# Output projection, two norms and the integer layer of a transformer kernel as one block over groups of four tiles

## The edit

The four blocks become one, `project_and_mlp`. Each norm is done for four tiles at a time by the class `Spread`, which the attention block uses already; the engines' programs interleave the groups by hand. The int8 weights are loaded by ScalarE's queue right behind the projection's loads, and widened between two groups. The inverses of the attention's sums use the PSUM banks of gate and up; the projection's results and the transposes use the four banks of the down projection. The split of the input reads the transposes straight from PSUM, by half groups; the copy `xT` is gone. The result is normed, added and stored by groups while later groups are computed, one store for each tile. `Spread`, not changed:

The diff, cut to its core:

```diff
-def normalise(nc, tag, x, xT=None, ident=None, dt=None, res=None, out=None):
+def normalise(nc, tag, x, xT=None, ident=None, dt=None, res=None):
...
-def project_rows(nc, tag, o_rows, w, of_head, y, norm):
...
-def int8_mlp(nc, xT, wg, wu, wdn, sg, su, sd, y, norm):
...
+class Quantised:
...
+    def load(self, eng, a):
+        eng.dma_start(self.raw[:, 0], a["w_gate"].rearrange("(k p) n -> p k n", p=P)).then_inc(self.g_loaded, 16)
+        eng.dma_start(self.raw[:, 1], a["w_up"].rearrange("(k p) n -> p k n", p=P)).then_inc(self.u_loaded, 16)
+        eng.dma_start(self.rawd[:], a["w_down"].rearrange("(k p) n -> p k n", p=P)).then_inc(self.d_loaded, 16)
+        eng.dma_start(self.s[:, 0], a["s_gate"].rearrange("(c p) -> p c", p=P), allow_slow_non_contiguous=True
+                      ).then_inc(self.s_loaded, 16)
+        eng.dma_start(self.s[:, 1], a["s_up"].rearrange("(c p) -> p c", p=P), allow_slow_non_contiguous=True
+                      ).then_inc(self.s_loaded, 16)
+        eng.dma_start(self.sd[:], a["s_down"][0:1, :].broadcast_to([P, D])).then_inc(self.s_loaded, 16)
+    def widen(self, dve):
+        nc = self.nc
+        for i, loaded in enumerate((self.g_loaded, self.u_loaded)):
+            dve.wait_ge(loaded, 16)
+            nc.vector.tensor_copy(self.w[:, i], self.raw[:, i].bitcast(I8)).then_inc(self.widened, 1)
+        dve.wait_ge(self.s_loaded, 48)
+        nc.vector.tensor_scalar(self.half[:], self.s[:, 0], 0.5, None, ALU.mult).then_inc(self.scales, 1)
+        nc.vector.scalar_tensor_tensor(out=self.both[:], in0=self.s[:, 0], scalar=0.5, in1=self.s[:, 1],
+                                       op0=ALU.mult, op1=ALU.mult).then_inc(self.scales, 1)
+    def widen_down(self, pool):
+        pool.wait_ge(self.d_loaded, 16)
+        self.nc.gpsimd.tensor_copy(self.wd[:], self.rawd[:].bitcast(I8)).then_inc(self.down_widened, 1)
...
+def project_and_mlp(nc, o_rows, a, xf, y, ident, out):
...
         gu = c.ps("gu", [P, 2, 2, 512], F32)
         dn = c.ps("dn", [P, 4, 512], F32)
+        inverse, acc = gu, dn[:, 0:2]
+        turned = dn[:, 2:4].rearrange("p s (k i n) -> p s k i n", k=KC, n=P)
...
         @block.sync
...
+            for p in range(T):
+                sp.wait_ge(added, p + 1)
+                sp.dma_start(tokens_out[:, tile_at(p), :], xf[:, tile_at(p), :]).then_inc(out_stored, 16)
+            sp.wait_ge(out_stored, 16 * T)
 
 
         @block.tensor
...
+            def project_o(n):
+                pe.wait_ge(divided, n + 1)
+                for p in tiles(n):
+                    if p >= 2:
+                        pe.wait_ge(y1_made, p - 1)
+                    for k in range(KC):
+                        last = nc.tensor.matmul(acc[:, p % 2, 0:D], o[:, n, k, p % GT * P:(p % GT + 1) * P], wo[:, k, :],
+                                                start=(k == 0), stop=(k == KC - 1))
+                    last.then_inc(acc_ready, 1)
+
+            def turn_x(g):
+                for h in (2 * g, 2 * g + 1):
+                    pe.wait_ge(xn_ready, 2 * (h + 1))
+                    if h >= 2:
+                        pe.wait_ge(remains, h - 1)
+                    for k in range(KC):
+                        for i in range(2):
+                            last = nc.tensor.transpose(turned[:, h % 2, k, i, :], xn[:, 2 * h + i, k * P:(k + 1) * P], ident[:])
+                    last.then_inc(x_turned, 1)
...
             def project(g, i):
                 n = GT * g + i
                 pe.wait_ge(fused, FC * (g + 1))
+                if n == 0:
+                    pe.wait_ge(weights.down_widened, 1)
+                    pe.wait_ge(y1_made, T)
+                if n == 2:
+                    pe.wait_ge(remains, 2 * NG)
...
+            pe.wait_ge(head_loaded, 16)
+            spread_inverses(0)
+            spread_inverses(1)
+            pe.wait_ge(wo_loaded, 16)
+            project_o(0)
+            spread_inverses(2)
+            project_o(1)
+            spread_inverses(3)
+            project_o(2)
+            project_o(3)
+            turn_x(0)
+            for g in range(1, NG):
+                gate_up(0, 2 * g - 2)
+                gate_up(0, 2 * g - 1)
+                turn_x(g)
+            gate_up(0, FC - 2)
+            gate_up(0, FC - 1)
...
         @block.gpsimd
+            nc.gpsimd.memset(power[:], 0.5).then_inc(power_set, 1)
+            weights.widen_down(pool)
+            pool.wait_ge(power_set, 1)
+            of_o.root(pool, 0, power)
+            for g in range(1, NG):
+                of_o.root(pool, g, power)
+                of_x.root(pool, g - 1, power)
+            of_x.root(pool, NG - 1, power)
             wipe(pool)
+            for g in range(NG):
+                of_y.root(pool, g, power)
 
         @block.scalar
...
+            def round_high(g):
+                for h in (2 * g, 2 * g + 1):
+                    act.wait_ge(x_turned, h + 1)
+                    nc.scalar.copy(xs[:, 0, :, pair(h)], turned[:, h % 2].rearrange("p k i n -> p k (i n)")).then_inc(high, 1)
+
+            def round_middle(g):
+                act.wait_ge(remains, 2 * (g + 1))
+                nc.scalar.copy(xs[:, 1, :, tokens(g)], rest[:, g % 2]).then_inc(middle, 1)
...
+            weights.load(act, a)
+            copy_y(0)
+            copy_y(1)
+            norm_y(0)
+            copy_y(2)
+            norm_y(1)
+            norm_x(0)
+            copy_y(3)
+            round_high(0)
+            round_middle(0)
+            norm_y(2)
+            norm_x(1)
+            tanh(0)
+            norm_y(3)
+            tanh(1)
+            round_high(1)
+            round_middle(1)
+            norm_x(2)
+            tanh(2)
+            tanh(3)
+            round_high(2)
+            round_middle(2)
+            norm_x(3)
+            tanh(4)
+            tanh(5)
+            round_high(3)
+            round_middle(3)
+            for n in range(6, FC * NG):
+                tanh(n)
+                if n % FC == 4 and n // FC >= 2:
+                    normalise_y(n // FC - 2)
+            normalise_y(NG - 2)
+            normalise_y(NG - 1)
 
         @block.vector
...
+            def count_o(g):
+                for p in tiles(g):
+                    dve.wait_ge(y1_made, p + 1)
+                    of_o.count(p, y1[:, p, :])
+                of_o.spread(dve, g)
+
+            def residual_x(g):
+                for p in tiles(g):
+                    dve.wait_ge(y1_normed, p + 1)
+                    nc.vector.tensor_tensor(out=xf[:, tile_at(p), :], in0=xf[:, tile_at(p), :], in1=y1[:, p, :],
+                                            op=ALU.add).then_inc(x_added, 1)
+                    if p % GT:
+                        dve.wait_ge(x_added, p)
+                        of_x.count(p - 1, xf[:, tile_at(p - 1), :])
+                p = GT * (g + 1) - 1
+                dve.wait_ge(x_added, p + 1)
+                of_x.count(p, xf[:, tile_at(p), :])
+                of_x.spread(dve, g)
...
+            divide(0)
+            divide(1)
+            count_o(0)
+            divide(2)
+            of_o.invert(dve, 0)
+            weights.widen(dve)
+            count_o(1)
+            residual_x(0)
+            divide(3)
+            of_o.invert(dve, 1)
+            of_x.invert(dve, 0)
+            count_o(2)
+            residual_x(1)
+            less_high(0)
+            of_o.invert(dve, 2)
+            less_middle(0)
+            of_x.invert(dve, 1)
+            count_o(3)
+            residual_x(2)
+            silu(0)
+            of_o.invert(dve, 3)
+            silu(1)
+            less_high(1)
+            of_x.invert(dve, 2)
+            less_middle(1)
+            residual_x(3)
+            silu(2)
+            silu(3)
+            less_high(2)
+            less_middle(2)
+            of_x.invert(dve, 3)
+            silu(4)
+            silu(5)
+            less_high(3)
+            less_middle(3)
+            silu(6)
+            silu(7)
...
+                        count(n - 1)
+                    if g and i == 0:
+                        of_y.spread(dve, g - 1)
+                    if g and i == 1:
+                        of_y.invert(dve, g - 1)
+                    if g and i == 3:
+                        residual(g - 1)
+            count(T - 1)
+            of_y.spread(dve, NG - 1)
+            of_y.invert(dve, NG - 1)
+            residual(NG - 1)
...
-        norm = Norm(nc, Core(nc, ctx, "res"), False)
-        forget_attention(nc, a, x1, xf, y, norm, out_rows, chosen, q1_rows, k1_rows, ident_f, ident_b, mask)
-        with ExitStack() as layer:
-            xT = Core(nc, layer, "m1").sb("xT", [P, KC, B * S], F32)
-            normalise(nc, "n3", xf, xT, ident_f, F32, res=(xf, y, norm))
-            retire()
-            norm.signals()
-            int8_mlp(nc, xT, a["w_gate"], a["w_up"], a["w_down"], a["s_gate"], a["s_up"], a["s_down"], y, norm)
-            normalise(nc, "r3", xf, res=(xf, y, norm), out=out)
```

(124 more changed lines are left out.)

83 lines of the change are left out of this document (23 added, 60 removed).

## The computation

```python
def _layernorm(x, axis=-1, eps=1e-05):
    m = jnp.mean(x, axis=axis, keepdims=True)
    v = jnp.var(x, axis=axis, keepdims=True)
    return (x - m) / jnp.sqrt(v + eps)
...
        return o @ Wo.T                                   # end of _L1_attn_ref
...
    def _L1_ffn_ref(x, w_gate, w_up, w_down, s_gate, s_up, s_down):
        def _qmatmul(x, w_int8, scale):
            y = jnp.einsum('bsh,ho->bso', x, w_int8.astype(x.dtype))
            return y * scale
        gate = jax.nn.silu(_qmatmul(x, w_gate, s_gate))   # 256 -> 1024
        up = _qmatmul(x, w_up, s_up)
        fuse = gate * up
        return _qmatmul(fuse, w_down, s_down)             # 1024 -> 256
...
    x = x + _layernorm(_L1_attn_ref(_layernorm(x, axis=-1), ...), axis=-1)
    x = x + _layernorm(_L1_ffn_ref(_layernorm(x, axis=-1), ...), axis=-1)
    return x
```

## The kernel as it stood

| what | value |
|---|---|
| time, median of 3 (lowest to highest) | 1643.47 us (1643.35 to 1645.5) |
| the profiled execution: its time, its span | 1642.51 us, 1640.8 us |
| TensorE (PE) busy | 1184.4 us, 72% |
| VectorE (DVE) busy | 1180.0 us, 72% |
| ScalarE (ACT) busy | 900.1 us, 55% |
| GpSimd (POOL) busy | 423.0 us, 26% |

### Profiler output for the unedited kernel

The page is one execution under the profiler, slowest core; times in us unless marked ns, Lnnn a source line. Parts: engine busy times, 40 slices in busy tenths (PEclk is TensorE's granted clock), DMA queues, the critical chain, the costliest instruction groups (busy, mean ns, idle before and its releaser), DMA issues. The chain is left out here.

```text
span 1640.8 us, 26458 instructions
## 1 busy us (share of the span) xinstructions
PE 1184.4 (72%) x7733; PEld 575.1 (35%) x7733; DVE 1180.0 (72%) x3554; ACT 900.1 (55%) x1763; POOL 423.0 (26%) x570
## 2 busy tenths in 40 slices
PE   2465555565541599993557999999999999739994
PEld 1112212121121366662334333333333333324664
DVE  4799999999966644444846888888888887366443
ACT  2688988988853244332553556566566666243112
POOL 0212122122112677774300122221222212010000
PEclk9655555555555699997788999999999999768998
DMA  1346666656534422225425111111111110300001
GB/s 58 93 102 126 134 103 124 133 106 122 109 66 132 107 77 78 78 78 162 132 97 176 36 43 59 47 51 54 45 59 47 51 53 27 74 11 13 1 1 52
DMA packets 224779, 127.84 MB, mean 78 GB/s; under 512 B 168278, under 2 KB 204246, under 8 KB 224382
## 3 DMA queue, kind: packets, MB, share of 16 engines
q1 hardware_dynamic: 208398, 101.22, 25.3%
q0 software_dynamic: 6320, 15.54, 3.0%
q10 hardware_dynamic: 9920, 9.37, 2.2%
HBM read 54.51 MB, written 37.62 MB: 56 GB/s over the span
## 5 line engine op out<-in xcount | busy, mean ns | idle before, releaser
L1889 ACT ACTIVATE qkv_made<-qkv_lower 128x1024 f32<-128x1024 f32 (+3 forms) x256 | 212.5, 865 | 126.4 <-PE qkv_lower L1712 126.3
L2055 DVE CUSTOM_DVE_ANT_0 all_y<-qkv_upper,all_mask 128x128 bf16<-128x128 f32 (+3 forms) x512 | 238.8, 486 | 31.5 <-PE qkv_upper L1677 27.0
L1712 PE MATMUL qkv_lower<-all_y,l_k 128*128 128x384 bf16 (+3 forms) x768 | 235.7, 329 | 25.0 <-ACT qkv_made L1889 23.5
L1677 PE MATMUL qkv_upper<-l_k,all_y 128*128 128x512 bf16 (+3 forms) x768 | 235.7, 329 | 18.7 <-DVE all_y L2076 8.8
L1936 POOL TENSOR_SCALAR_AFFINE_SELECT qkv_made<-qkv_made 128x256 f32<-128x256 f32 x256 | 102.5, 406 | 459.8 <-ACT qkv_made L1889 383.8
L527 PE MATMUL a_sc<-a_k,a_q 16*128 16x512 bf16 (+3 forms) x384 | 167.2, 504 | 56.7 <-DVE a_mx L673 49.4
L576 ACT ACTIVATE a_rows<-a_rows 128x128 bf16<-128x128 bf16 (+7 forms) x256 | 173.4, 677 | 63.1 <-DVE a_rows L683 59.0
L673 DVE CUSTOM_DVE_ANT_0 a_rows<-a_sc,all_mask 128x128 bf16<-128x128 f32 (+7 forms) x256 | 192.9, 754 | 17.8 <-PE a_sc L527 16.8
L2059 DVE TENSOR_REDUCE qkv_mx<-qkv_upper 128x1 f32<-128x512 f32 x256 | 176.0, 688 | 39.3 <-PE qkv_upper L1677 39.3
L1731 PE MATMUL qkv_upper<-qkv_made,qkv_v_heads 128*32 128x384 f32 (+3 forms) x1920 | 176.6, 431 | 0.0
L585 ACT ACTIVATE a_unread<-a_rows 128x128 bf16<-128x128 bf16 (+7 forms) x256 | 170.7, 667 | 0.0
(11 more groups left out here) (253 smaller groups left out, 1932.5 us busy)
## 6 DMA issues: line engine op xcount, KB each, us to landing
qkv_made<-out_rows SPq DMA_DIRECT2D x16, 512.0 KB, 8.0
l_k<-k_rows SPq DMA_DIRECT2D x64, 128.0 KB
o_rows<-qkv_made SPq DMA_DIRECT2D x32, 256.0 KB, 2.0
all_y<-q_rows SPq DMA_DIRECT2D x128, 48.0 KB
a_turned_sb<-a_rows SPq DMA_TRANSPOSE x256, 2.6
a_raw<-in_gate ACTq DMA_DIRECT2D x16, 224.0 KB, 3.3
a_raw<-in_up ACTq DMA_DIRECT2D x16, 224.0 KB, 4.1
ride_wd<-in_down SPq DMA_DIRECT2D x1, 3584.0 KB, 17.2
```

The source lines that it names most:

```text
L1677: nc.tensor.matmul(row[:, n % SLOTS, 0:w], q_sb[:, u % RING, POS[qb] * P:(POS[qb] + 1) * P], k_sb[:, u % RING, h, lo:lo + w], start=True, ...
L1712: last = nc.tensor.matmul(st[:, n % 2, to + first:to + end], k_sb[:, u % RING, h, kb * P:(kb + 1) * P], q_sb[:, u % RING, first:end], star ...
L1889: nc.scalar.activation(probs[:, n % GR, lo:hi], st[:, n % 2, lo:hi], ACT.Exp).then_inc(exp_done, 1)
L2055: nc.vector.tensor_tensor_reduce(out=passed[:, n % SLOTS, 0:w], in0=tile[:, 0:w], in1=mask[:, at:at + w], scale=1.0, scalar=-3e38, op0=ALU ...
```

## A guess before measuring

Two whole-batch norms were taken to hold TensorE before the first gate, TensorE to set the pace for 141 us, then a third norm. Head 11 us plus end 9: 1643.5 - 20 = about 1624 us, range 1613 to 1634.

## Measured

The edit saved 1.5% of the run time.

The kernel after takes 1620.56 us (median of 7 runs, 1616.97 to 1621.28), the kernel before, timed beside it, 1645.25 us (8 runs). The ratio is 0.9846, with a 95% interval of 0.9835 to 0.9857: 24.7 us faster by the medians. The profiled execution spans 1616.9 us where before it was 1640.8.

A forecast was written before the change was run, and what follows sets the result against it.

The forecast's parts named there:

- The first gate earlier by 27 us, at about 1452: Head of the last part: the first gate matmul starts once four tiles pass both norms, about 1452, 27 us earlier.
- TensorE mostly waits in the 57.9 us before its first gate: Kernel before, second division to first gate matmul (1421.2 to 1479.1): TensorE mostly waits for two whole-batch norms.
- 16 us given back: First eight chunks: sharing VectorE with remaining norms, splits and eight silus makes TensorE wait, perhaps lose clock; costs 16 us.
- Net 11 us at the head: Head: first gate 27 us earlier, less 16 us given back in the first eight chunks, leaves 11 us gained.
- 9 us at the end: After the last result: only four tiles left to root, norm, add and store, about 11 us instead of 20.5.
- The way to the other side: In-order programs end the eighth chunk some 15 us later, eating the end's 9 us: about 1649 us; slower had 0.04.

## Review

### Why the prediction was right, and where its terms were off

The forecast was 1624 us, 20 us less, with a range of 1613 to 1634; measured were 1620.56 us, 24.7 us less. The main cause of the gain is the grouping by four tiles, in two places. At the head it lets TensorE start the integer layer's first eight chunks while the later groups are still normed: with the norms over all 16 tiles and the transposes copied first, the last block took 13.6 us more of the 23.7 that the change saved there. At the end it leaves four tiles instead of sixteen behind the last result: with only the last norm and the stores over all tiles again the block took 8.1 us more. With both undone, what was left of the change (one block, weights loaded early) took 0.998 of the time before, 1.8 us of the block.

- **The first gate earlier by 27 us, at about 1452.** Measured 29.2 us, at 1449.85. The order on VectorE was read rightly: the widening, a division and the second group's statistics and residual stand ahead of the first group there. The forecast gave no lengths for the single steps, so which of them was 2.2 us too long is not known. It also left out a wait on TensorE: the first group's tiles were normed at 1442.8, but their transposes stand behind the last group's projection, which had waited 2.6 us for ScalarE (to 1443.1), and began at 1444.9.
- **TensorE mostly waits in the 57.9 us before its first gate.** This reading was off: it was busy for 27.5 us of them. The wait for the two norms was 23.9 us, and 6.3 more went to the split. The row of the kernel before, with the wait in brackets:

```profile
...
1465.69 6.22 PE L261 MATMUL n_turned<-all_ident_f,n_xn 128*128 128x128 f32 x28 [23.86 <-DVE n_xn L185]
...
```

  No term of the forecast's sum rests on it.
- **16 us given back, because TensorE waits among the first eight chunks and may lose clock.** This term was the one most off: measured 12.4 us. No sum stood behind the 16, so that it came within 4 us is partly luck. It has three parts, in rows of the kernel after, one of which, the transposes, the forecast did not name. The waits of TensorE in that stretch, by the waits view (waiting instruction, what it waited for: us in total, times, longest):

```profile
PE last_gu L2140 <- DVE last_fuse L2327: 5.3, 4, 3.1
PE last_gu L2140 <- DVE last_xs L2316: 3.9, 1, 3.9
PE last_dn L2127 <- ACT last_xn L2214: 0.8, 2, 0.5
```

  The second row is the wait ahead of the first gate; the other two make 6.1 us up to the ninth chunk, nearly all of it for VectorE's silu. The longest, 3.1 us, comes from the order of the programs: TensorE had done the third chunk at 1461.2, but its tanh stands behind a norm of four tiles on ScalarE and began at 1466.0, and its silu behind the last group's residual and statistics on VectorE, at 1468.4. 3.4 us more are the transposes of the groups 1 to 3, which stood before the gates in the old order. The last 3.0 us are the matmuls themselves: 26.8 us for the 96 of them against 23.8 before, at a mean granted clock of 0.83 against 0.88. In both kernels the first of these matmuls run at 0.50 (1449.85 to 1451 here, 1479.08 to 1481 before); the kernel after falls there a second time. A gap, two chunks, a short stretch with transposes, and two more chunks, by the windows view (columns: stretch, length, busy us of PE, PEld, DVE, ACT, POOL, granted clock, DMA share, GB/s):

```profile
1464.66:1469.95 5.29, 1.32 (x9) 0.84 (x8) 5.22 (x17) 3.54 (x7) 1.01 (x1) 0.88 0.00 0
1469.95:1478.03 8.08, 8.07 (x26) 3.23 (x27) 4.19 (x8) 3.69 (x6) 0.00 (x0) 0.66 0.00 1
1478.03:1479.34 1.31, 0.88 (x9) 0.64 (x6) 1.27 (x3) 1.27 (x3) 0.00 (x0) 1.00 0.00 0
1479.34:1484.69 5.35, 5.34 (x24) 2.27 (x24) 4.20 (x6) 2.01 (x3) 0.00 (x0) 1.00 0.00 0
```

  Behind the first row, 5.3 us in which TensorE was busy for 1.3, two chunks took 8.1 us at a mean clock of 0.66: it was 0.50, or 1.2 GHz, from 1472 to 1473 and 1.00, or 2.4 GHz, from 1476 to 1477. Two later ones took 5.35 us at 1.00. The Trainium skill, page "TensorE: Matmul & The Clock Gate", Part 1, says that the clock has the two levels 1.2 and 2.4 GHz and follows how busy TensorE has just been; the rows agree. The gap cost 2.7 us beyond its own length here; with the same head in another execution, that with 30 unused semaphores, the clock fell a little later (0.50 from 1475 to 1477) and the two chunks behind the gap took 7.0 us, 1.7 us more than the later two.
- **Net 11 us at the head.** Measured 16.9 us up to the last result (29.2 - 12.4, and 0.1 in the rest). This is where the forecast fell short: 2 us in the start, 4 in what was given back.
- **9 us at the end, about 11 us left of 20.5.** Measured 7.0, with 13.56 us left. The 2.5 us that were left above the forecast's 11 lie in two places. From the last result to the end of the last addition it took 7.0 us; had the stretch behind it stayed at 5.4, the forecast left 5.6 for this. The third group's four additions (1.41 us, from 1604.02) stand ahead of the last tile's statistics in VectorE's program, in the middle of the last chain; the forecast did not count them. Behind the last addition the stretch grew from 5.4 to 6.6 us: the merged block holds 30 more semaphores that the program clears when all is stored, and the forecast did not count these either. With 30 unused semaphores more, this stretch grew from 6.6 to 8.7 us, so the merge's own 30 cost about 2.1 us. Stores of one tile instead of four gave 1.2 us back (with stores of four tiles in the merged block it was 7.8). The errors, 6 us too little at the head and 2 too much at the end, partly cancel in the sum.
- **The way to the other side, that the in-order programs delay the eighth chunk by 15 us against before.** It did not come: the eighth chunk ended at 1484.7 us, 17.8 us earlier than before (1502.5).

Two rivals for the head fell. If the missing boundary between the transposes and the integer layer had carried it, the run with only the norms over all tiles would have kept over half of the 16.9 us; it lost 11.5 us by the trace and 14 by the times, up to 2.5 of them by an order of the transposes that it changed too. If the norms running group under group had been enough, moving the first eight chunks behind them would have cost at most 3 us; it cost 8.0 by the trace and about 12 by the times (interval 9 to 15). How the head's 13.6 us divide between that overlap and the rest is therefore open by some microseconds (8.0 against 5.6 by the trace); that the overlap is the larger part is shown by both.

### What to carry to other kernels

Where a stage in which TensorE waits for a norm stands before one in which TensorE is the limit, pass the norm by groups and put the second stage's first matmuls between the groups' norms: the gain is the earlier start, less what the other engines' work does to those first matmuls (here 29.2 - 12.4 us). The Trainium skill, page "Perfetto Trace Analysis", section "Optimization Strategy", says that a kernel whose most-contended engine changes over time may gain from interleaving those regimes; here moving the eight chunks out from between the norms cost 8 us by the trace. At the end of a kernel everything behind the last matmul is worth its full length: a root over four columns instead of sixteen (1.0 against 2.9 us), four tiles instead of sixteen (2.1 against 8.0 us), and fewer semaphores to clear.

### What the runs showed of the hardware

Clearing semaphores at the end of the program cost 0.07 us each, in full on the path: with 30 more of them the stretch from the last result to the end took 15.7 us instead of 13.6. TensorE's clock fell to 0.50 in a stretch of 5.3 us in which it was busy for 1.3, and two chunks took 8.1 us where the next two took 5.35 at 1.00; in another execution of the same head the two chunks took 7.0 us, so the same gap cost 2.7 us more once and 1.7 the other time.
